# Two-layer cross-attention on eight cores: bias rows through DRAM, seven weight slots, whole-grain evacuations, and new orders on every engine

### What is the reference?

```python
# x, ctx: (16, 128, 256); layer 0, with channels and positions as named here:
q = einsum('bcn,dc->bnd', x, Wq) + bq;  k = einsum('bcn,dc->bdn', ctx, Wk) + bk   # 16 wide
v = einsum('bcn,dc->bdn', ctx, Wv) + bv
x = einsum('bcm,bnm->bcn', v, softmax(einsum('bnd,bdm->bnm', q, k))) + x
for i in (1, 2):                       # 16 heads of 128, weights 256 x 2048
    h = layer_norm(x) * ln_scale[i] + ln_offset[i]
    qh = h @ wq[i] + bq[i];  kh = ctx @ wk[i] + bk[i];  vh = ctx @ wv[i] + bv[i]
    kh, vh = concat(kh, bias_k[i]), concat(vh, bias_v[i])     # one key and value more: 129
    x = x + softmax(qh @ kh.T / sqrt(128)) @ vh @ wo[i] + bo[i]
h = layer_norm(x) * ln_mlp_scale + ln_mlp_offset
out = x + gelu(h @ w_fc1 + b_fc1) @ w_fc2 + b_fc2
```

### What was edited?

- bv minus bias_v is computed once for all eight groups in eight partitions (GpSimd), stored to DRAM, and each group's row is loaded by a broadcast of 256 KB straight to its place. Rows no longer use raw slots, of which there are seven.
- The key bias is no longer added to the keys; the extra key is bias_k minus bk instead. That shifts all scores of one query alike, which softmax drops. A key grain leaves its bank in one instruction, a query grain too (with a scaled query bias made once by GpSimd).
- The first key weight is one load, after x, and is still split in halves. Layer 0's queries and keys share memory with an output weight slot.
- ScalarE makes the high part of a normalised input (`norm_hi`), VectorE the low part (`norm_lo`).
- TensorE begins with six products of zeros; ScalarE issues one small load at its start.
- All five orders are new: layer 0's values come before its queries, layer 0's scores after two key grains, and all eight key grains and four value grains of the first layer before its first query grain.

```diff
-RAW = 6
+RAW = 7
     "tensor": """
-        context, l0_keys, l0_queries 0, l0_queries 1, l0_values, l0_scores 0, l0_scores 1, k 0, k 1,
-        l0_transposes 0, l0_transposes 1, l0_out 0, l0_out 1, k 2, k 3, norm_out 0 0, norm_out 0 1, k 4, k 5, q 0,
-        q 1, q 2, scores 0, q 3, v 0, scores 1, v 1, transposes 0, v 2, scores 2, q 4, values 0, q 5, transposes 1,
+        fill 6, context, l0_keys, l0_values, l0_queries 0, l0_queries 1, k 0, k 1, l0_scores 0, l0_scores 1,
+        k 2, k 3, l0_transposes 0, k 4, l0_transposes 1, l0_out 0, l0_out 1, k 5, k 6, k 7, v 0, norm_out 0
+        0, norm_out 0 1, v 1, v 2, v 3, q 0, q 1, q 2, q 3, v 4, scores 0, v 5, scores 1, v 6, v 7, scores
...
     "sync": """
-        ctx, l0w, load first 0, x, load first 1, load k 1, prm, load k 2, load q 0, load row 1, load v 1, load v 0,
-        load row 0, load q 1, load q 2, load k 3, load row 2, load v 2, load row 3, bo, load o 0, load q 3,
+        ctx, l0w, x, load k 0, load k 1, load k 2, load v 0, rows, load k 3, prm, load q 1, load v 1,
+        store_rows, load q 0, load k 4, row 0, row 1, load o 1, load v 3, load v 2, load o 2, row 2, load q
+        2, load k 5, row 3, load v 4, load q 3, load o 0, row 4, load k 6, load v 5, load o 3, bo, load q 4,
...
+                    if step == "rows":
+                        sp.dma_start(bias_rows, rows_all.rearrange("s (t f) -> s t f", t=2)).then_inc(in_loaded["rows"], 16)
+                    if step == "store_rows":
+                        sp.wait_ge(rows_subtracted, 1)
+                        sp.dma_start(bvd_dram, bias_rows[:, 0, :]).then_inc(rows_stored, 16)
+                    if step == "row":
+                        n, = at
+                        sp.wait_ge(rows_stored, 16)
+                        if n >= ROWS:
+                            sp.wait_ge(evac["v"], B * (n - ROWS + 1))
+                        sp.dma_start(bvd[:, n % ROWS, :], bvd_dram[n].partition_broadcast(P)).then_inc(row_loaded[n % ROWS], 16)
...
-                    pool.tensor_tensor(KT[:, n % KEYS, :, :, P],
-                                       prm[:, n * PB + BIASK:n * PB + BIASK + HG].unsqueeze(2).to_broadcast([P, HG, B]),
-                                       ones[:, :].unsqueeze(2).to_broadcast([P, HG, B]), ALU.mult).then_inc(kcol_ready, 1)
+                    bias_key, bk = (prm[:, n * PB + what:n * PB + what + HG].unsqueeze(2).to_broadcast([P, HG, B])
+                                    for what in (BIASK, BK))
+                    pool.tensor_tensor(KT[:, n % KEYS, :, :, P], bias_key, bk, ALU.subtract).then_inc(kcol_ready, 1)
...
+                def fillers(count):
+                    pe.wait_ge(zeros_ready, 1)
+                    for _ in range(count):
+                        pe.matmul(proj_ps[0][:, 0:P], zeros, zeros, start=True, stop=True)
...
+                act.dma_start(touch[:, :], w_all[:, 0, 0, 0:16]).then_inc(touched, 16)
...
-                        for i in range(2):
-                            h = 2 * half + i
-                            last = act.activation(KT[:, n % KEYS, h, :, 0:P],
-                                                  bank_of(("k", j))[:, i * R:(i + 1) * R].rearrange("p (b t) -> p b t", b=B),
-                                                  ACT.Identity, bias=bias(n, BK, h))
-                        last.then_inc(evac["k"], 1)
+                        act.activation(KT[:, n % KEYS, 2 * half:2 * half + 2, :, 0:P],
+                                       bank_of(("k", j))[:, :].rearrange("p (h b t) -> p h b t", h=2, b=B),
+                                       ACT.Identity).then_inc(evac["k"], 1)
...
-                        dve.wait_ge(row_ready, n + 1)
+                        dve.wait_ge(row_loaded[n % ROWS], 16 * (n // ROWS + 1))
...
-                        for i in range(2):
-                            h = 2 * half + i
-                            at_col = n * PB + BQ + h
-                            last = dve.tensor_scalar(QT[:, n % QUERIES, h, :], bank_of(("q", j))[:, i * R:(i + 1) * R],
-                                                     prm[:, at_col:at_col + 1], SCALE, ALU.add, ALU.mult)
-                        last.then_inc(evac["q"], 1)
+                        dve.scalar_tensor_tensor(QT[:, n % QUERIES, 2 * half:2 * half + 2, :],
+                                                 bank_of(("q", j))[:, :].rearrange("p (h r) -> p h r", h=2), SCALE,
+                                                 bq_scaled[:, n, 2 * half:2 * half + 2].unsqueeze(2).to_broadcast([P, 2, R]),
+                                                 ALU.mult, ALU.add).then_inc(evac["q"], 1)
```

More of the change, by code:

```diff
@@ L79 @@
[L79 to L83, removed]
@@ L84 @@
-        transposes 13, values 12, v 15, transposes 14, values 13, outputs 11, values 14, transposes 15, outputs 12,
-        values 15, outputs 13, outputs 14, norm_out 2 0, outputs 15, fc1 0 0, fc1 0 1, norm_out 2 1, fc2 0 0 0,
-        fc2 0 0 1, fc1 1 0, fc1 1 1, fc2 0 1 0, fc2 0 1 1, fc2 1 0 0, fc2 1 0 1, fc2 1 1 0, fc2 1 1 1""",
-    "scalar": """
[L88 to L100, removed]
@@ L101 @@
-    "vector": """
[L102 to L116, removed]
@@ L117 @@
-    "gpsimd": """
[L118 to L124, removed]
@@ new lines @@
+        k 2, k 3, l0_transposes 0, k 4, l0_transposes 1, l0_out 0, l0_out 1, k 5, k 6, k 7, v 0, norm_out 0
+        0, norm_out 0 1, v 1, v 2, v 3, q 0, q 1, q 2, q 3, v 4, scores 0, v 5, scores 1, v 6, v 7, scores
+        2, transposes 0, q 4, values 0, scores 3, transposes 1, q 5, q 6, transposes 2, values 1, scores 4,
+        q 7, k 8, values 2, transposes 3, outputs 0, outputs 1, scores 5, transposes 4, values 3, v 8, v 9,
+        v 10, v 11, scores 6, outputs 2, scores 7, values 4, transposes 5, outputs 3, transposes 6, values
@@ new lines @@
+        5, outputs 4, k 9, values 6, transposes 7, k 10, values 7, outputs 5, outputs 6, k 11, norm_out 1 0,
+        outputs 7, v 12, k 12, norm_out 1 1, k 13, k 14, q 8, q 9, q 10, scores 8, q 11, scores 9, k 15, v
+        13, scores 10, transposes 8, q 12, q 13, values 8, transposes 9, scores 11, values 9, q 14, q 15,
+        outputs 8, transposes 10, scores 12, values 10, transposes 11, scores 13, v 14, transposes 12,
+        scores 14, values 11, outputs 9, v 15, scores 15, transposes 13, values 12, outputs 10, transposes
@@ new lines @@
+        14, values 13, outputs 11, values 14, outputs 12, transposes 15, outputs 13, values 15, norm_out 2
+        0, outputs 14, fc1 0 0, outputs 15, fc1 0 1, fc2 0 0 0, norm_out 2 1, fc2 0 0 1, fc1 1 0, fc1 1 1,
+        fc2 0 1 0, fc2 0 1 1, fc2 1 0 0, fc2 1 0 1, fc2 1 1 0, fc2 1 1 1""",
+    "scalar": """
+        context, l0_keys, split_hi first 0, split_hi first 1, l0_queries 0, l0_queries 1, split_hi k 1, k 0,
+        split_hi k 2, k 1, l0_values, l0_exps 0, l0_exps 1, k 2, split_hi k 3, l0_transposes 0, k 3, k 4,
+        l0_transposes 1, split_hi v 0, split_hi v 1, split_hi q 0, k 5, k 6, split_hi k 4, k 7, split_hi q
+        1, split_hi o 1, norm_hi 0 0, norm_hi 0 1, split_hi v 2, split_hi v 3, split_hi o 2, split_hi q 2,
+        exps 0, split_hi v 4, exps 1, split_hi q 3, split_hi o 0, transposes 0, exps 2, split_hi k 5, exps
+        3, transposes 1, split_hi k 6, ctx_hi 0, exps 4, transposes 2, split_hi v 5, k 8, ctx_hi 1, split_hi
+        q 4, transposes 3, ctx_hi 2, exps 5, split_hi q 5, transposes 4, ctx_hi 3, split_hi o 3, split_hi v
+        6, exps 6, transposes 5, ctx_hi 4, transposes 6, exps 7, k 9, split_hi k 7, ctx_hi 5, transposes 7,
+        ctx_hi 6, k 10, ctx_hi 7, split_hi o 4, k 11, split_hi o 6, norm_hi 1 0, k 12, split_hi v 7, norm_hi
+        1 1, k 13, k 14, split_hi q 6, exps 8, exps 9, k 15, split_hi q 7, split_hi v 8, transposes 8, exps
+        10, transposes 9, ctx_hi 8, exps 11, ctx_hi 9, transposes 10, exps 12, transposes 11, exps 13,
+        split_hi o 5, exps 14, ctx_hi 10, ctx_hi 11, split_hi o 7, transposes 12, exps 15, transposes 13,
+        ctx_hi 12, transposes 14, split_hi v 9, gelu_table, ctx_hi 13, ctx_hi 14, transposes 15, ctx_hi 15,
+        gelu 0 0 0, gelu 0 0 1, gelu 0 1 0, gelu 0 1 1, gelu 1 0 0, gelu 1 0 1, gelu 1 1 0, gelu 1 1 1""",
@@ new lines @@
+    "vector": """
+        context, split_lo first 0, l0_keys, l0_queries 0, l0_queries 1, split_lo k 1, l0_max 0, l0_max 1,
+        l0_norm 0, l0_norm 1, split_lo k 3, l0_out 0, l0_out 1, stats 0 0, stats 0 1, xn 0 0, split_lo v 0,
+        xn 0 1, split_lo q 0, split_lo v 1, v 0, norm_out 0 0, norm_out 0 1, v 1, norm_lo 0 0, norm_lo 0 1,
+        v 2, split_lo k 4, v 3, q 0, q 1, q 2, split_lo o 1, q 3, max 0, v 4, max 1, v 5, split_lo v 4,
+        recip 0, v 6, v 7, recip 1, max 2, split_lo o 0, split_lo q 3, recip 2, max 3, q 4, values 0, q 5, q
+        6, max 4, values 1, recip 3, recip 4, q 7, ctx_lo 0, ctx_lo 1, values 2, split_lo k 6, split_lo q 4,
+        max 5, split_lo v 5, values 3, recip 5, v 8, ctx_lo 2, v 9, split_lo o 3, ctx_lo 3, v 10, max 6, v
```

(112 more changed lines are left out.)

13 lines of the change are left out of this document (5 added, 8 removed).

### What does the profiler show before the change?

One profiled execution on the slowest core, in us unless ns is written; L12 is line 12 of the kernel. 1 busy time (PEld: TensorE's weight loads), 2 busy tenths in 40 slices (PEclk: granted clock), 3 DMA queues, 4 the chain that ended last, 5 costly groups with the idle time before them and its releaser, 6 DMA issues.

```text
span 168.3 us, 3252 instructions; the slowest of 8 cores (163.5 to 168.3 us)
## 1 busy us (share of the span) xinstructions
PE 154.2 (92%) x1154; PEld 145.9 (87%) x1154; DVE 116.9 (69%) x225; ACT 99.9 (59%) x262; POOL 82.4 (49%) x69
## 2 busy tenths in 40 slices
PE   0679895799999799999999999999999999999993
PEld 0259695898999699989999999999989999999993
DVE  0066989658787589986865875866489574785891
ACT  3168865055737897496851368565784748354540
POOL 1020379002289056848398606859673565037420
PEclk9999999789999999999999999999999999999999
DMA  3698882301999964708506606054810000820001
GB/s 100 151 338 258 274 217 90 125 2 38 149 286 310 407 238 170 232 18 282 220 0 243 260 13 239 4 182 194 305 73 0 0 0 6 277 96 4 0 0 62
DMA packets 7871, 24.67 MB, mean 147 GB/s; under 512 B 816, under 2 KB 2352, under 8 KB 7728
## 3 DMA queue, kind: packets, MB, share of 16 engines
q1 hardware_dynamic: 7856, 24.48, 44.9%
HBM read 24.21 MB, written 0.26 MB: 145 GB/s over the span
## 4 chain that ended last, share of the span: by engine, by line
PE 77%; DMA 11%; DVE 5%; issue 2%; ACT 1%; SPq 1%
PE bank L272 52%; PE bank L524 7%; DMA raw<-w_all 7%; PE bank L500 7%; PE bank L553 4%; DMA x<-x_in 4%; PE bank L511 3%; DVE hT_hi L738 2%; DVE wq_lo L284 1%; PE bank L442 1%; PE bank L447 1%; DVE ln_t L730 1%; ACT wq_hi L585 1%; PE bank L482 1%; PE bank L475 1%
## 5 line engine op out<-in xcount | busy, mean ns | idle before, releaser
L383 POOL TENSOR_TENSOR prob<-prob,rinv 128x512 f32<-128x512 f32 x16 | 19.4, 1213 | 28.8 <-DVE rinv L774 28.8
L636 ACT ACTIVATE prob<-bank,nmax 128x129 f32<-128x129 f32 x64 | 22.7, 370 | 7.9 <-DVE nmax L767 7.9
L272 PE MATMUL bank<-hT_hi,wq_hi 128*128 128x256 f32 x64 | 19.6, 305 | 3.8 <-DVE hT_lo L740 2.7
L760 DVE TENSOR_SCALAR qT<-bank,params 128x256 f32<-128x256 f32 x32 | 13.9, 477 | 10.1 <-PE bank L272 10.1
L624 ACT ACTIVATE kT<-bank,params 128x256 f32<-128x256 f32 x32 | 13.2, 476 | 11.7 <-PE bank L272 11.7
L272 PE MATMUL bank<-ctxT_hi,wk_hi 128*128 128x256 f32 x64 | 19.1, 298 | 0.0
L272 PE MATMUL bank<-wo_hi,cTs_hi 128*128 128x256 f32 x64 | 18.8, 294 | 0.1
L272 PE MATMUL bank<-hT_hi,wq_lo 128*128 128x256 f32 x64 | 18.8, 293 | 0.0
L272 PE MATMUL bank<-hT_lo,wq_hi 128*128 128x256 f32 x64 | 18.8, 293 | 0.0
L272 PE MATMUL bank<-ctxT_lo,wk_hi 128*128 128x256 f32 x64 | 18.2, 285 | 0.0
L272 PE MATMUL bank<-ctxT_hi,wk_lo 128*128 128x256 f32 x64 | 18.2, 285 | 0.0
(11 more groups left out here) (99 smaller groups left out, 448.4 us busy)
## 6 DMA issues: line engine op xcount, KB each, us to landing
raw<-w_all SPq DMA_DIRECT2D x33, 512.0 KB, 6.4
raw<-rows_all SPq DMA_DIRECT2D x8, 512.0 KB, 6.3
v<-fc_in SPq DMA_DIRECT2D x1, 1024.0 KB, 5.6
raw<-w_all SPq DMA_DIRECT2D x2, 256.0 KB, 7.5
bo_rows<-bo_all SPq DMA_DIRECT2D x1, 384.0 KB, 11.3
cin<-ctx_in SPq DMA_DIRECT2D x1, 256.0 KB, 3.5
x<-x_in SPq DMA_DIRECT2D x1, 256.0 KB, 7.1
out<-x SPq DMA_DIRECT2D x2, 128.0 KB, 1.7
```

Of the source, the lines that this page charges most:

```text
L272: mm = pe.matmul(out_ap, w[a], m[b], start=first and n == 0, stop=last and n == 2)
L383: pool.tensor_tensor(prob[:, u % 2, :, 0:P], prob[:, u % 2, :, 0:P], rinv[:, u % 2, :].unsqueeze(2).to_broadcast([P, HG, P]), ALU.mult).th ...
L636: last = act.activation(prob[:, u % 2, h, :], score_ps[half][:, j * TS:(j + 1) * TS], ACT.Exp, bias=nmax[:, u % 2, half, j:j + 1], accum_o ...
L760: last = dve.tensor_scalar(QT[:, n % QUERIES, h, :], bank_of(("q", j))[:, i * R:(i + 1) * R], prm[:, at_col:at_col + 1], SCALE, ALU.add, A ...
```

### How long did it take before?

| what | value |
|---|---|
| measured time, median of 3 | 173.32 us (173.0 to 174.76) |
| span of the profiled execution, slowest core (7) | 168.3 us |
| spans of the eight cores | 163.5 to 168.3 us |
| mean granted TensorE clock by core | 0.979 to 1.000 |
| TensorE busy (PE) | 154.2 us, 92% |
| VectorE, ScalarE, GpSimd busy | 116.9, 99.9, 82.4 us |
| TensorE busy in 0 to 21 us | 13.53 of 21 us |
| in 21 to 42 us | 18.16 of 21 us |
| in 42 to 63 us | 19.81 of 21 us |
| in 63 to 147 us | all of it |
| in 147 to 168 us | 18.64 of 21 us |
| moved by DMA | 24.67 MB |
| last output product ends | 165.76 us |

### What happened to the run time?

Run time went down by 2.9%.

The changed kernel took 168.24 us (median of 4 executions), the kernel before beside it 173.16 us. The ratio is 0.9708 (95% interval 0.9641 to 0.9774): 2.9% faster. Times are medians of all executions; some executions run in a slower state of the chip, and the ratios leave these out, so a ratio is not quite that of the two medians. Spans by core went from 163.5 to 168.3 us in the one trace of before to 161.6 to 166.8 us.

A forecast was written before the change was run, and what follows sets the result against it. TensorE was taken to bound the kernel, with gains possible only ahead of 58 us. Gains of 1.8 + 2.7 + 1.4 + 1.2 + 1.0 = 8.1 us, less 1.6 us, took 173.3 to 166.8 us, range 163.3 to 170.8.

The forecast's parts named there:

- The layer-0 output, covered by other grains: Before the first query grain: some 11 us of other products instead of about 3 remove TensorE's 2.7 us wait.
- half clock behind it: After the empty stretch at 28 us: about fifteen products at half the clock regain their pace, 1.4 us off.
- Late weights: TensorE's wait for a query weight: bias rows off raw slots, a seventh slot and half the row traffic take 1.2 us.
- New waits: Given back, 1.6 us: all engine orders new, first value grains held for their bias row, whole first key weight after x.
- x earlier: Start of the kernel: loading x third instead of fourth takes 1.8 us off TensorE's 2.4 us wait for it.
- Fillers: First-layer products between 9.6 and 14.7 us: six products of zeros raise TensorE's pace earlier, 1.0 us off.
- Evacuations: From 58 to 166 us: one instruction for two on ScalarE and VectorE buys nothing by itself, as TensorE is busy.
- Bias row through DRAM: Strongest way to end slower: row lands late, TensorE stalls some 6 us, half clock 3 us more; about 175.5 us, slower 0.06.

### Why was the prediction right, and which of its steps were not?

The prediction was 166.8 us, in a range of 163.3 to 170.8 us. Measured were 168.24 us against 173.16 us, so 4.9 us were gained where 6.5 were forecast. The sign and the range were right, and so was the stretch in which the gain was made (ahead of 58 us). Three sizes were not: the fillers gained nothing, new waits took some 4 us instead of the 1.6 us set aside for them, and whole-grain evacuations were worth some 0.4 to 0.8 us instead of nothing.

To see where time went when the order of products differs, count for each core what TensorE lost: the time until a given amount of products was done, less that amount. A product counts at the pace of the products behind 90 us (0.12 us from start to start for 256 columns, 0.23 for 512, 0.11 for 128; 144.6 us in all, fillers left out), so waits and slow products both count as lost. These are estimates from one profiled execution of each kernel, means over the eight cores. The first 20 us of products were done at 35.0 to 38.4 us in the kernel before and at 29.6 to 32.8 us in the changed one.

| kernel | time, us | lost in the first 8 us of products | from 8 to 20 | from 20 to 40 | behind 40 | in all |
|---|---|---|---|---|---|---|
| before | 173.16 | 12.7 | 4.0 | 1.0 | 1.2 | 18.9 |
| changed | 168.24 | 9.6 | 1.6 | 3.1 | 2.1 | 16.5 |
| changed, four value grains back behind the queries | 173.92 | 9.2 | 6.9 | 3.6 | 2.2 | 21.9 |
| changed, six raw slots | 171.57 | 9.1 | 1.5 | 5.9 | 3.6 | 20.2 |
| changed, two instructions for each key and query evacuation | 168.99 | 8.9 | 1.9 | 3.4 | 2.9 | 17.1 |
| changed, no fillers, no small first load | 167.62 | 8.4 | 2.3 | 2.7 | 2.2 | 15.5 |
| new code, old orders | 173.80 | 11.0 | 5.2 | 2.3 | 0.1 | 18.6 |
| new code, old orders, three steps moved | 168.43 | 11.2 | 5.6 | -0.2 | 0.0 | 16.5 |

- **Main cause.** TensorE comes to its key products sooner and no longer stands for the split layer-0 output. By the first 20 us of products that is a lead of 5.4 us (16.7 us lost before, 11.3 us after), and the stretches behind them take 3.0 us of it back. With the four value grains put back behind the queries, 6.9 us instead of 1.6 us were lost from 8 to 20 us of products, and the kernel took 173.92 us, all of the gain gone. The lead holds only if weights keep coming: with six raw slots instead of seven, the two stretches behind it lost 9.5 us instead of 5.2 us, and the kernel took 171.57 us (0.9979 of the kernel before). The earlier start (9.6 instead of 12.7 us lost) was not taken back by a run of its own; its share is read from the traces alone.
- **The layer-0 output, covered by other grains (booked 2.7 us, and 1.4 us of half clock behind it).** The step holds. The wait at the first query product fell from 2.7 us to 0 to 0.5 us on six cores (2.3 and 2.4 us on the other two, for value evacuations), and on the slowest core the clock at 32 to 34 us is 1.00 instead of 0.50. Its sizes are off in two ways. The prediction set 11 us of other products against 3; counted alike, from the last layer-0 output product to the first query product, the cover went from 6.6 to 11.2 us on the slowest cores, and the output needed 9.2 us. And the half clock belonged to cores 1 and 7, which lost 4.9 us from 8 to 20 us of products; five others, with nearly the same wait, stayed at full clock and lost 3.4 to 3.5 us.
- **Late weights (booked 1.2 us).** In the trace of the kernel before TensorE waited 0 to 1.9 us by core for a query weight. In the changed one it waits for none behind the first key weight, but late weights still reach it by way of ScalarE: on cores 0, 4 and 5 ScalarE stood 2.3 to 3.2 us for a value weight ahead of its exponentials, and TensorE then waited 0.7 to 1.6 us at the scores. So this loss was not taken away, and on the slowest core it brought half the clock with it. How much they cost with a queue that stands longer was shown by another kernel, with all new code and the old orders. It took 173.80 us: four of its cores waited 2.6 to 3.8 us for a query weight at 58 to 61 us and lost 22.1 to 24.5 us in all, the other four lost 13.8 to 14.6 us. With three steps moved so that its queue no longer stood still (the load of a bias row behind six other loads, and both splits of one value weight earlier), the weights were on time, the share in which the DMA engines were busy from 28 to 44 us went from between 0.20 and 0.30 to between 0.73 and 0.95, and the kernel took 168.43 us (0.9735 of the kernel before, 0.9650 to 0.9820). TensorE's order was still the old one.
- **Two ways to one time.** So the new order of TensorE is not the only way. The kernel with TensorE's old order loses 5.6 us from 8 to 20 us of products (4.0 us before) and nothing behind; the changed one loses 1.6 us there and 5.2 us behind. Each avoids what the other pays. No kernel with both was built.
- **New waits (1.6 us given back).** This term was mis-sized most. Behind 20 us of products TensorE loses 5.2 us in the changed kernel, against 2.2 us before, of which 1.0 us were late weights: some 4 us of new waits. They are for value evacuations at the first query product (2.3 and 2.4 us on two cores), for query evacuations (up to 0.8 us), and for exponentials that empty the bank of the scores late (up to 1.6 us), with slow products behind them on the slowest core. Behind 40 us of products, where the prediction saw no change, 0.9 us more are lost than before.
- **x earlier (booked 1.8 us).** The wait for x fell from 2.4 to 0.8 us on the slowest cores, nearly as booked, and right behind it came a new one of 2.4 us for the first key weight, now a single load behind x. The first key product started at 10.3 to 11.3 us on the eight cores instead of 12.3 to 14.5 us.
- **Fillers (booked 1.0 us).** This step failed. The fillers did raise the pace, and the four query products of layer 0 took 1.06 instead of 1.99 us, but TensorE then only waited longer for the key weight. Behind that wait the pace fell to half at the first key products on five of the eight cores, and without fillers (and without ScalarE's small load) on none. Without them the kernel took 167.62 us (0.9705).
- **Evacuations (booked 0).** Behind 40 us of products, two instructions a grain cost the changed kernel 0.8 us (2.9 against 2.1 us lost, on every core alike), and its time was 168.99 us (0.9796, 0.9667 to 0.9926). In the kernel before, whole-grain evacuations alone took the loss there from 1.2 to 0.9 us, and the time to 0.9843 (0.9741 to 0.9946). TensorE is busy all of that stretch by the windows, but its products do not follow each other at full pace.
- **Bias row through DRAM (feared, 6 us).** It did no harm of that size: TensorE waited for value evacuations 2.3 and 2.4 us on two cores and at most 0.5 us on the others.

What stays open: the traces of the kernel before are one execution, the fastest of forty. Its mean core took 166.1 us, where the median of the other 39 was 167.8 us, so some 1.7 us of its usual losses were not seen. Late weights may be among them: in the one trace of that kernel with whole-grain evacuations they cost up to 2.6 us.

### What carries over to other kernels?

Where the order of work changes, compare how much was lost by the time that the same amount of products was done, stretch by stretch: here a lead of 5.4 us behind the first 20 us of products had shrunk to 2.5 us at the end, which neither the time nor a list of waits shows. Where one queue issues all loads in order, look at the windows in which the DMA engines are idle although TensorE will need weights 15 us later, and find the one step that the queue stands on; in the kernel with the new code and the old orders three moved steps took 173.80 us to 168.43 us. Read the slowest core and the fastest beside each other: in that kernel they were 10 us apart, and what divided them was late weights, not an engine. And a wait that is shortened pays only if nothing stands right behind it: here the fillers made layer 0 faster and gained nothing.

### What did the runs show of the hardware?

The cores can differ much in what the loads bring, in one and the same execution. With the old orders and the new code the even cores had 324 to 337 GB/s from 44 to 60 us and ended at 160.9 to 161.7 us, the odd ones 171 to 205 GB/s and 169.3 to 171.7 us. In the next executions of that kernel it was mostly one core of a pair (0 and 1, 2 and 3, ...) that came out slow, now the even one, now the odd one. The Trainium skill says on its page "HBM Reference", in the section "Specifications (TRN2)", that the two cores of a pair share the bandwidth of their memory. The trace fits that in so far as it is within each pair that the cores differ (core 0 with 336 and core 1 with 171 GB/s in the same window), but it does not prove it; why one of a pair comes first was not shown.

The granted clock fell behind some waits and not behind others of the same length. Behind the 2.7 us without work in the kernel before it was 0.50 at 32 to 34 us on core 7, and in the changed kernel 0.51 at 52 to 54 us on core 0, behind a wait of 1.3 us and another of 0.4 us. But core 4 of the kernel before waited 2.7 us for the same output and kept 1.00 from 28 to 44 us, and so did cores 0, 2, 3 and 6 behind 2.3 to 2.7 us. What sets the two apart was not shown. With the value grains back behind the queries, six of eight cores fell below 1.00 behind this wait.
